# Gates of a mixture of experts, copied to all partitions by two pairs of transfers instead of one pair

**Profiler page.** One profiled execution on the slowest core, in us unless ns is written; L12 is line 12 of the kernel. 1 busy time (PEld: TensorE's weight loads), 2 busy tenths in 40 slices (PEclk: granted clock), 3 DMA queues, 4 the chain that ended last, 5 costly groups with the idle time before them and its releaser, 6 DMA issues. The chain is left out here.

```text
span 1440.0 us, 17664 instructions
## 1 busy us (share of the span) xinstructions
PE 1235.8 (86%) x5325; PEld 741.7 (52%) x5325; DVE 921.8 (64%) x3415; ACT 479.8 (33%) x860; POOL 339.9 (24%) x603
## 2 busy tenths in 40 slices
PE   4786967998899799899989979989687529999996
PEld 3444544555366355455546635554354426666764
DVE  6867896768668577766867867777975381211110
ACT  3534431163053316214332430532313323232221
POOL 4224120033023103202222220321203212432331
PEclk9787978999999999899989999999898759999999
DMA  9002003000300400120030040020000124533321
GB/s 290 20 16 60 18 1 74 18 1 16 89 19 1 104 18 1 44 61 18 15 90 18 1 104 15 3 60 31 8 1 1 60 99 148 142 112 89 92 38 19
DMA packets 45097, 72.54 MB, mean 50 GB/s; under 512 B 8293, under 2 KB 26952, under 8 KB 44874
## 3 DMA queue, kind: packets, MB, share of 16 engines
q1 hardware_dynamic: 38858, 62.88, 15.0%
q0 software_dynamic: 6144, 8.52, 3.4%
HBM read 58.27 MB, written 13.07 MB: 50 GB/s over the span
## 5 line engine op out<-in xcount | busy, mean ns | idle before, releaser
L832 POOL TENSOR_SCALAR ve<-mv 128x2 f32<-128x2 f32 x74 | 17.2, 232 | 536.5 <-DVE mv L1100 536.3
L1672 PE MATMUL ps<-x,keys 128*128 128x512 f32 x256 | 131.3, 639 | 12.8 <-DVE hT L1194 12.8
L1838 PE MATMUL ps<-hT,values 128*128 128x512 f32 x256 | 122.7, 609 | 0.0
L2288 PE MATMUL experts_ps<-experts_yT,experts_fc 128*128 128x512 f32 x256 | 113.6, 602 | 1.2 <-ACT experts_yT L2213 1.2
L2300 PE MATMUL experts_ps<-experts_fc,experts_hT 128*128 128x256 f32 x512 | 112.0, 379 | 0.8 <-ACT experts_hT L2225 0.8
L1672 PE MATMUL ps<-zT_second,w 128*128 128x512 f32 x224 | 104.5, 606 | 6.3 <-ACT big L1613 3.9
L2300 PEld LDWEIGHTS experts_ps<-experts_fc,experts_hT 128*128 128x128 f32 x512 | 96.6, 190 | 14.6 <-ACT experts_hT L2225 1.6
L1672 PE MATMUL ps<-w,big 128*128 128x256 f32 x448 | 99.0, 379 | 0.8 <-ACT big L1613 0.8
L2197 DVE SCALAR_TENSOR_TENSOR experts_o<-experts_ps,experts_wh,experts_b2w 128x256 f32<-128x256 f32 x32 | 15.5, 484 | 128.7 <-PE experts_ps L2300 128.7
L2225 ACT ACTIVATE experts_hT<-experts_ps,experts_b 128x512 f32<-128x512 f32 x64 | 44.0, 687 | 157.0 <-PE experts_ps L2288 157.0
L1672 PEld LDWEIGHTS ps<-w,big 128*128 128x128 f32 x448 | 84.1, 190 | 12.5 <-ACT big L1613 1.6
(11 more groups left out here) (445 smaller groups left out, 2496.7 us busy)
## 6 DMA issues: line engine op xcount, KB each, us to landing
gT<-expert_gates SPq DMA_DIRECT2D x16, 1024.0 KB, 9.7
experts_fc<-in_fc1T SPq DMA_DIRECT2D x8, 1024.0 KB, 5.1
experts_fc<-in_fc2T SPq DMA_DIRECT2D x8, 1024.0 KB, 8.6
xT<-in_xT SPq DMA_DIRECT2D x8, 512.0 KB, 3.5
x<-in_x SPq DMA_DIRECT2D x8, 512.0 KB, 3.5
expert_table<-tb SPq DMA_DIRECT2D x7, 528.0 KB, 10.3
out_x<-x SPq DMA_DIRECT2D x7, 512.0 KB, 9.5
w<-in_W SPq DMA_DIRECT2D x2, 1024.0 KB, 9.3
```

The source lines that it names most:

```text
L832: nc.gpsimd.tensor_scalar(o, i, c, None, ALU.add).then_inc(*tick(*event))
L1672: last = nc.tensor.matmul(o, l, r_, start=start, stop=stop)
L1838: last = nc.tensor.matmul(bank("O2", k), S["values"][:, c, k * P:(k + 1) * P], hT[:, c % RING, :], start=(c == 0), stop=(c == HC - 1))
L2288: last = nc.tensor.matmul(g_bank(m), fc1[e % 3][:, k, m * P:(m + 1) * P], yT[e % 2][:, k, :], start=(k == 0), stop=(k == DC - 1))
```

**Starting point.**

| what | before |
|---|---|
| time, median of 3 runs | 1441.32 us (1435.3 to 1442.16) |
| profiled execution | 1441.77 us, span 1440.0 us |
| PE (TensorE matmul) busy | 1235.8 us, 86% |
| PEld (TensorE weight load) busy | 741.7 us, 52% |
| DVE (VectorE) busy | 921.8 us, 64% |
| ACT (ScalarE) busy | 479.8 us, 33% |
| POOL (GpSimd) busy | 339.9 us, 24% |
| granted TensorE clock, mean | 0.923 of full speed |
| relu with gates (line 1194), VectorE | 64 of them, 42.8 us busy, idle 58.2 us before them |
| transfers into `gT` (line 657) | 16, 1024 KB each |

**Task.**

```python
def _L0_ffn_ref(x, expert_sel, keys, values, route_scale):
    sel_probs = jax.nn.sigmoid(jnp.einsum('btd,ed->bte', x, expert_sel))
    _, sel_index = jax.lax.top_k(sel_probs, K)            # K = 4 of 16
    sel_val = jnp.take_along_axis(sel_probs, sel_index, axis=-1)
    sel_val = sel_val / jnp.clip(sel_val.sum(-1, keepdims=True), 1e-09)
    sel_val = sel_val * route_scale
    scores_all = jax.nn.relu(jnp.einsum('btd,edh->bteh', x, keys))
    values_all = jnp.einsum('bteh,ehv->btev', scores_all, values)
    selected = jnp.take_along_axis(values_all, sel_index[..., None], axis=2)
    return (selected * sel_val[..., None]).sum(axis=2)

x = x + _L0_xattn_ref(_layernorm(x), ...)     # first layer, attention
x = x + _L0_ffn_ref(_layernorm(x), ...)       # first layer, experts: here
x = x + _L1_xattn_ref(_layernorm(x), ...)     # second layer, attention
x = x + _L1_ffn_ref(_layernorm(x), ...)       # second layer, experts
```

**Change tried.**

`gT` is filled by four transfers instead of two: first chunks 0 to 3 for both halves of the partitions, then chunks 4 to 7 for both. Each pair counts on a semaphore of its own. The relu of chunk 0 waits for the first pair, the relu of chunk 4 for the second. The bytes are the same. Two other semaphores, each counted once in the whole run, are merged into one that is waited for at 2.

```diff
-    y.declare("gates_loaded", [("gates_loaded",)], by=32)
+    for half in HALVES:
+        y.declare(f"gates_loaded{half}", [("gates_loaded", half)], by=32)
...
-                sem_, _ = tick("gates_loaded")
                 by_half = S["gates"].rearrange("(c h) t -> h c t", h=2)
-                for h in range(2):
-                    sp.dma_start(gT[h * ES:(h + 1) * ES, :, :], by_half[h].partition_broadcast(ES)).then_inc(sem_, 16)
+                for half in HALVES:
+                    sem_, _ = tick("gates_loaded", half)
+                    chunks = slice(half * HC // 2, (half + 1) * HC // 2)
+                    for h in range(2):
+                        sp.dma_start(gT[h * ES:(h + 1) * ES, chunks, :], by_half[h, chunks].partition_broadcast(ES)).then_inc(sem_, 16)
...
             def relu(b, c):
                 v.wait_ge(*at(b, "filled", "H", c))
-                if c == 0:
-                    v.wait_ge(*at(b, "gates_loaded"))
+                if c in (0, HC // 2):
+                    v.wait_ge(*at(b, "gates_loaded", c // (HC // 2)))
...
-                    pe.wait_ge(bias_made, 1)
-                    pe.wait_ge(folded, 1)
+                    pe.wait_ge(bias_and_gain_folded, 2)
```

More of the change, by code:

```diff
@@ L598, in layers_block @@
         film_rows = sem("film_rows_split_and_placed")
-        centred, centre_copied, bias_filled, bias_made, folded = (sem(n) for n in ("centred", "centre_copied", "bias_filled", "bias_made", "gain_folded"))
+        centred, centre_copied, bias_filled, bias_and_gain_folded = (sem(n) for n in ("centred", "centre_copied", "bias_filled", "bias_and_gain_folded"))
         def first(b):
@@ L1046, in bias @@
                 v.wait_ge(w1_in, 80)
-                nc.vector.tensor_tensor(S["b1"][:], S["b1"][:], pc[:, 0, 0:HC], ALU.add).then_inc(bias_made, 1)
+                nc.vector.tensor_tensor(S["b1"][:], S["b1"][:], pc[:, 0, 0:HC], ALU.add).then_inc(bias_and_gain_folded, 1)
             def film_row(_):
@@ L1464, in bias @@
                     last = nc.scalar.mul(S["w1"][:, c, :], S["w1"][:, c, :], S["g_ffn"][:, c:c + 1])
-                last.then_inc(folded, 1)
+                last.then_inc(bias_and_gain_folded, 1)
             def centre(_, part):
```

**Forecast.** The prediction took TensorE, nearly always busy during the eight batches, to bound the kernel. Stalls of 12.8 us plus 5.5 us from the clock gave 18 us less, so about 1423 us, between 1412 and 1434.

**Outcome.** Change in run time: -1.4%.

| | before | changed kernel |
|---|---|---|
| time, median | 1441.74 us (1435.3 to 1450.02, 4 runs) | 1421.83 us (1420.18 to 1422.37, 4 runs) |
| ratio to before | | 0.9856, 95% interval 0.9825 to 0.9888 |
| span of the profiled execution | 1440.0 us | 1420.0 us |
| PE busy / not busy | 1235.8 / 204.2 us | 1231.5 / 188.5 us |

The kernel is 19.9 us (1.4%) faster. TensorE stands still 204.2 - 188.5 = 15.7 us less and is busy 4.3 us less, which makes up the 20.0 us of the spans.

A forecast was written before the change was run, and what follows sets the result against it.

The forecast's parts named there:

- Only TensorE's stalls count, not VectorE's wait: At each batch's first relu VectorE waits 44.4 us for gates; only the 12.8 us TensorE then waits, in seven stalls, counts.
- The halves land in turn, so the first comes about 4.5 us earlier: Old gate transfers land one after another, about 7.5 us and 4.5 us behind; chunks 0 to 3 come about 4.5 us earlier.
- The forecast's own figures, 12.4 less 7.5: Third batch: wait ended some 12.4 us after first issue; first transfer of the old pair lands after about 7.5 us.
- All 12.8 us of stalls at the relu go: The lead exceeds TensorE's longest stall at the relu, 3.4 us, so nearly all 12.8 us of these stalls go.
- 5.5 us from the clock behind three long stalls: Eight matmuls behind the third batch's stall lost 1.85 us; counted for three batches with such stalls, 5.5 us gained.
- may also take a few others away: VectorE, 4.5 us ahead in every batch, may also remove a few other stalls; no size given.
- The way to the other side: Four transfers share queues evenly, first pair no sooner; two more issues per batch cost 10 us, 1451 us; slower 0.03.

**Why the prediction was right in the time, and where its terms were off.**

The prediction said 1423 us, between 1412 and 1434, and the kernel took 1421.83.

**Main cause, shown.** The first relu of each batch no longer waits for gates that only the second half of the chunks needs. TensorE's stalls at that relu fell from 12.8 to 1.8 us, and its clock fell less often behind them. Four transfers with that early start undone took 1440.69 us, against 1442.51 of the kernel before in the same runs (ratio 0.9987, 0.9963 to 1.001); with it, 1421.83 against 1441.74. Neither the smaller transfers nor the merged semaphore has a part that can be measured.

**Only TensorE's stalls count, not VectorE's wait: held.** VectorE's waits for gates fell by 33.4 us (44.4 to 11.0), the time by 20. With the gates copied in the first batch alone, those of the others left out, no batch waited for gates and the time was 1423.92 us: the other 11.0 us were worth no gain.

**The halves land in turn, so the first comes about 4.5 us earlier: held, 5.0 us in the third batch.** From first issue to first relu it took 7.46 us and not 12.45; the lead was 4.4 to 5.2 us in the second to seventh batch. The forecast's own figures, 12.4 less 7.5, give 4.9. With the transfers reordered so that the first chunks were complete with the third of four, it took 9.91 us. The Trainium skill, page "DMA: Bandwidth & Descriptors", section "Rules for kernel authors", says that two transfers to disjoint halves of the partitions serialize; the pair before was such a pair, and the trace agrees, since in each batch one landed 7.4 to 7.8 us after its issue and the other 11.6 to 12.1.

**All 12.8 us of stalls at the relu go: 11.0 went.** The stalls fell from 12.8 to 1.8 us. The 1.2 us of the first batch stay, where no wait for gates is left in the changed kernel, and so do 0.3 us in each of two others.

**5.5 us from the clock behind three long stalls: held.** In the kernel before, the eight matmuls behind the stalls of 2.82, 3.34 and 3.40 us (third, fourth and seventh batch) took 5.61, 5.60 and 5.60 us. In the changed kernel TensorE has no stall there, and they took 3.76 us each time, 5.5 us less in all. That the stall brings the clock down is shown in the third and the seventh batch: with repeated matmuls in the stall, though the relu came no earlier, the eight took 3.86 us at a granted clock of 1.00, where they had taken 5.61 and 5.60 us at 0.66. In the fourth batch the filled kernel's clock was low ahead of the eight instead. Filling the three stalls brought 1442.51 - 1436.8 = 5.7 us (the ratio's interval, 0.9943 to 0.999, is 1.4 to 8.2 us). The Trainium skill, page "TensorE: Matmul & The Clock Gate", section "What's actually happening", says that an idle TensorE drops to 1.2 GHz; these rows agree.

The length of a stall alone does not decide it. With four transfers and the early start undone, a stall of 2.91 us was followed by eight matmuls in 3.86 us, at full clock, while stalls of 2.52 and 2.82 us in the same run were each followed by 5.61 us. In the kernel before, four matmuls with keys took 3.67 us behind a stall of 1.43 us.

**The terms that were missed: other stalls behind the same wait, and the clock behind two more.** The forecast counted only TensorE's waits for the relu and left the others without a price ("may also take a few others away"). VectorE works in order, so whatever stands behind the waiting relu is late too. In the last batch that was the output normalization of the batch before it. Timeline of the kernel before, then of the changed one:

```profile
969.60 0.69 DVE L1194 SCALAR_TENSOR_TENSOR hT<-ps,gT 128x512 f32<-128x512 f32 x1 [4.30 <-DMA gT<-expert_gates]
970.21 0.87 DVE L1375 SCALAR_TENSOR_TENSOR x<-yv,rstd,x 128x256 f32<-128x256 f32 x2
...
971.13 1.12 PE L1678 MATMUL ps<-ident,x 128*128 128x128 f32 x4 [3.25 <-DVE x L1375]
...
972.04 3.62 PE L1672 MATMUL ps<-x,keys 128*128 128x512 f32 x4
...
975.46 2.44 PE L1838 MATMUL ps<-hT,values 128*128 128x512 f32 x4
```
```profile
951.36 0.68 DVE L1197 SCALAR_TENSOR_TENSOR hT<-ps,gT 128x512 f32<-128x512 f32 x1
952.05 0.88 DVE L1378 SCALAR_TENSOR_TENSOR x<-yv,rstd,x 128x256 f32<-128x256 f32 x2
...
953.95 0.66 PE L1681 MATMUL ps<-ident,x 128*128 128x128 f32 x4
...
954.45 1.88 PE L1675 MATMUL ps<-x,keys 128*128 128x512 f32 x4
...
956.17 1.88 PE L1840 MATMUL ps<-hT,values 128*128 128x512 f32 x4
```

The wait of 4.30 us for gates held back line 1375 (1378 in the changed kernel), and TensorE stood 3.25 us for line 1375, not for the relu. Over the span such waits for this line fell from 3.4 to 0.2 us. With four transfers and the early start undone they were back at 2.7 us, so the early start takes them away. The clock fell behind this stall as well: the twelve matmuls took 1.12 + 3.62 + 2.44 = 7.18 us and then 0.66 + 1.88 + 1.88 = 4.42 us, 2.8 us less.

The second batch is the other place. Its stall of 1.43 us was among the 12.8 us, but nothing was counted for the clock behind it. Kernel before, then changed kernel, 1.7 us less:

```profile
249.52 3.67 PE L1672 MATMUL ps<-x,keys 128*128 128x512 f32 x4 [1.43 <-DVE hT L1194]
```
```profile
248.23 1.94 PE L1675 MATMUL ps<-x,keys 128*128 128x512 f32 x4
```

**The sum came out close in part by luck.** The terms of the two profiled executions, in us:

| term | forecast | measured |
|---|---|---|
| TensorE's waits for the relu | -12.8 | -11.0 |
| its waits for the output normalization | no price | -3.2 |
| its other waits, net of small ones both ways | none | -1.5 |
| clock behind the three long stalls | -5.5 | -5.5 |
| clock in the second and the last batch | none | -4.5 |
| all other matmuls | none | +5.7 |
| sum | -18.3 | -20.0 |

Gains of 9.2 us that had no price stand against 5.7 us of slower matmuls elsewhere and 1.8 us of stalls that stayed. Of the 5.7 us, 2.1 lie in the first 105.6 us, before any gates are copied (TensorE busy 71.00 us before, 73.12 us in the changed kernel), so at least these are not the change's doing.

**The way to the other side fell.** Two more issues of about 0.63 us did not delay anything: with the relu waiting for both pairs the waits for gates were 40.9 us, fewer than the 44.4 before. And the second pair is never waited for: the six waits for gates left in the changed kernel (3.37, 0.67, 1.21, 2.60, 1.27 and 1.87 us) are all at the first relu of a batch.

**What to carry to other kernels.**

Where transfers issued one behind the other land in that order, let the consumer wait for the piece it uses first, and order them by first use; look in the trace for the least and the greatest time from issue to landing, whose distance is what a split can bring. Price such a change by the stalls of the engine that bounds the kernel, and look for them also behind the instructions that queue up after the waiting one, not only at the tile that was late. A stall of TensorE can cost more than its length: here most of those of 2.5 to 3.4 us, and one of 1.43 us, were followed by 1.7 to 2.8 us lost at the lower clock, though one of 2.91 us was not. Once the stalls are gone, a further lead brings nothing: half the lead gave 1423.36 us, all of it 1421.83, no wait at all 1423.92.

**What was not expected of the hardware.**

Cutting 1 MB transfers into 512 KB ones made the whole land no later (11.84 to 12.27 us from first issue to relu over the eight batches, against 12.37 to 12.84).

The granted clock differs between executions in stretches that the change leaves alike. From the gates of the sixth batch to those of the seventh, first the kernel before, then the changed one (bounds, us; PE, PEld, DVE, ACT and POOL busy; granted clock; DMA share; GB/s):

```profile
727.30:847.70 120.40, 111.49 (x438) 64.93 (x439) 90.59 (x373) 43.12 (x85) 28.38 (x65) 0.96 0.14 37
```
```profile
714.30:837.70 123.40, 114.47 (x438) 66.61 (x439) 92.06 (x376) 43.17 (x85) 28.37 (x65) 0.93 0.14 36
```

The same 438 matmuls took 3.0 us more at 0.93 than at 0.96, although VectorE's wait was shorter. The same stretch took 120.5 us with the gates copied in the first batch alone and 123.4 us in the kernel before with three stalls filled with repeated matmuls, so it goes with neither the early nor the late gates. In the stretch ahead of it, from the gates of the fifth batch to those of the sixth, it went the other way: TensorE was busy 116.58 us in the kernel before and 114.32 us in the changed one, though the matmuls with keys and values took 30.3 us in both. What brings the clock down longer in some executions stays open.
